# Interleaving convolution and quantisation chunk by chunk, and moving the scale computation ahead of the window's end

### Which function is being tuned?

```python
def act_quant(x):
    scale = 127.0 / jnp.clip(jnp.max(jnp.abs(x), axis=-1, keepdims=True), 1e-05)
    return jnp.clip(jnp.round(x * scale), -128, 127) / scale
def bit_linear(x, w):            # weights rounded to -1, 0, 1 times a scale
    xq = x + jax.lax.stop_gradient(act_quant(x) - x)
    wq = w + jax.lax.stop_gradient(weight_quant(w) - w)
    return jnp.einsum('bsd,hd->bsh', xq, wq)
...
x = _layernorm(x + attention(x, key_tokens, value_tokens))
h = bit_linear(x, w1)                       # 1024 -> 4096
h = depthwise_conv1d(h.transpose(0, 2, 1), conv_w, conv_b).transpose(0, 2, 1)
h = jax.nn.silu(h)
x = _layernorm(x + bit_linear(h, w2))       # 4096 -> 1024
```

### Which lines change?

Four things are done. The convolution of chunk k for window w+1 is emitted right before the quantisation of chunk k for window w, instead of eight and eight; GpSimd's closing add of the convolution follows the quantisation. `emit_finals` for window w+1 is emitted between the two halves of the tail of window w, with its small tiles in other PSUM columns and in two sets of `bsml` columns. The SiLU and maximum are emitted after the matmuls of an octet, so those of the last 16 chunks stand before the tail. The row broadcast in `emit_sprep` uses pA in place of pC.

```diff
-        O("gpsimd", lambda g, hc=hc: g.tensor_tensor(
-            hc_buf[:, hc * TW:(hc + 1) * TW], ca[hc % 2][:],
-            ca3[hc % 2][:], ALU.add),
...
+        st["conv_p2"].append((w, hc, c2_ok, c3_ok))
+
+    def emit_conv_adds():
+        for (w, hc, c2_ok, c3_ok) in st["conv_p2"]:
+            O("gpsimd", lambda g, hc=hc: g.tensor_tensor(
+                hc_buf[:, hc * TW:(hc + 1) * TW], ca[hc % 2][:],
+                ca3[hc % 2][:], ALU.add),
+                W(c2_ok, c3_ok,
+                  st["hc_last"][hc] if st["hc_last"] is not None else None,
...
     for w in range(nW):
         sc.mark(f"win{w}")
-        s2_ok, rh2_ok, dbg_ok = emit_finals(w)
+        s2_ok, rh2_ok, dbg_ok = st["nxt"]
...
         for ks in octets:
+            for k in ks:
+                if w + 1 < nW:
+                    emit_conv_chunk(w + 1, k)
+                emit_quant_chunk(w, k, s2_ok, dbg_ok, hq_cnt, hc_last)
+                emit_conv_adds()
+            emit_mm4_octet(w, ks, hq_cnt, mm4_done)
             flush_silu()
-            for k in ks:
-                emit_quant_chunk(w, k, s2_ok, dbg_ok, hq_cnt, hc_last)
-            if w + 1 < nW:
-                for hc in ks:
-                    emit_conv_chunk(w + 1, hc)
-            emit_mm4_octet(w, ks, hq_cnt, mm4_done)
...
         emit_mm4_c1n1(w, mm4_done)
         emit_tail_c0(w, yld, rh2_ok, mm4_done)
+        if w + 1 < nW:
+            st["nxt"] = emit_finals(w + 1)
         yld = O("sync", lambda s, w=w: s.dma_start(
             out=y_win[:],
             in_=y_sc[TW * w + 128:TW * w + 256, :]),
             W(lastB["ywin"], last["y"]), "qyl", 16)
         emit_tail_c1(w, yld, rh2_ok, mm4_done)
         lastB["hq"] = sc.cur("pe")
-        lastB["S2"] = sc.cur("ve")
-        flush_silu()
         if w + 2 < nW:
             win_loads[w + 2] = emit_win_loads(w + 2)
             s_oks[w + 2] = emit_sprep(w + 2)
```

More of the change, by code:

```diff
@@ L684, in build_core @@
                                "row2", "ywin", "bsml_ac",
-                               "Srow0", "Srow1", "S0", "S1", "pA2",
+                               "Srow0", "Srow1", "S0", "S1", "pA2", "pbt",
                                "mslot0", "mslot1", "mslot2", "mslot3")}
@@ L739, in emit_sprep @@
         srow_ok = sc.cur("ve")
-        O("tensor", lambda t, wb=wb: t.matmul(pC[:, 0:TW + 2], ones_f1[:],
+        O("tensor", lambda t, wb=wb: t.matmul(pA[:, 512:512 + TW + 2], ones_f1[:],
                                               Srow[wb][:], start=True, stop=True),
-          W(srow_ok, lastB["pC"]), "pe")
-        O("vector", lambda v, wb=wb: v.tensor_copy(S_sb[wb][:], pC[:, 0:TW + 2]),
+          W(srow_ok, lastB["pA1"]), "pe")
+        O("vector", lambda v, wb=wb: v.tensor_copy(S_sb[wb][:],
+                                                   pA[:, 512:512 + TW + 2]),
           W(sc.cur("pe"), lastB[f"S{wb}"], sc.cur("ve")), "ve")
-        lastB["pC"] = sc.cur("ve")
+        lastB["pA1"] = sc.cur("ve")
         lastB[f"Srow{wb}"] = sc.cur("ve")
@@ L755, in build_core @@
     octets = [list(range(o, min(o + 8, h32))) for o in range(0, h32, 8)]
-    st = {"hq_prev": None, "dbg_gate": None, "pend_silu": [], "i32ac": [None, None]}
+    st = {"hq_prev": None, "dbg_gate": None, "pend_silu": [], "conv_p2": [], "i32ac": [None, None]}
     def emit_conv_chunk(w, hc):
@@ L803, in emit_conv_chunk @@
         c2_ok = sc.cur("ve")
-        O("gpsimd", lambda g, hc=hc: g.tensor_tensor(
-            hc_buf[:, hc * TW:(hc + 1) * TW], ca[hc % 2][:],
-            ca3[hc % 2][:], ALU.add),
[L807 to L814, removed]
+        st["conv_p2"].append((w, hc, c2_ok, c3_ok))
[6 more added lines that the diff above has]
+                  st["hc_last"][hc] if st["hc_last"] is not None else None,
+                  st["dbg_gate"] if w == 1 else None,
+                  sc.cur("gp")), "gp")
+            lastB[f"ca{hc % 2}"] = sc.cur("gp")
+            lastB[f"ca3{hc % 2}"] = sc.cur("gp")
+            if hc % gsz == gsz - 1:
+                st["pend_silu"].append((w, hc // gsz))
+        st["conv_p2"] = []
     def emit_silu_group(w, gq):
@@ L829, in emit_finals @@
     def emit_finals(w):
+        b0 = 8 * (w % 2)
         O("vector", lambda v: v.reduce_max(
@@ L833, in emit_finals @@
         mbuf_ok = sc.cur("ve")
+        pbt = (258, 770)
         for c in range(2):
             O("tensor", lambda t, c=c: t.transpose(
-                pC[:, 128 * c:128 * (c + 1)], mbuf[:, 128 * c:128 * (c + 1)],
+                pB[:, pbt[c]:pbt[c] + 128], mbuf[:, 128 * c:128 * (c + 1)],
                 identf[:]),
-                W(mbuf_ok, lastB["pC"]) if c == 0 else (),
+                W(mbuf_ok, lastB["pbt"]) if c == 0 else (),
                 "pe" if c == 1 else None)
         lastB["m8"] = sc.cur("pe")
[L841 to L846, removed]
+        for c in range(2):
+            O("vector", lambda v, c=c, b0=b0: v.reduce_max(
+                bsml[:, b0 + c:b0 + c + 1], pB[:, pbt[c]:pbt[c] + 128],
+                axis=AX.X),
+                W(sc.cur("pe"), lastB["bsml_ac"], sc.cur("ve"))
+                if c == 0 else W(sc.cur("ve")), "ve")
+        lastB["pbt"] = sc.cur("ve")
+        O("vector", lambda v, b0=b0: v.tensor_scalar(
+            bsml[:, b0:b0 + 2], bsml[:, b0:b0 + 2], 1e-5, None, ALU.max),
           W(sc.cur("ve")), "ve")
-        O("vector", lambda v: v.tensor_scalar(bsml[:, 2:4], bsml[:, 0:2],
-                                              m2s_col[:], None, ALU.mult),
+        O("vector", lambda v, b0=b0: v.tensor_scalar(
+            bsml[:, b0 + 2:b0 + 4], bsml[:, b0:b0 + 2],
+            m2s_col[:], None, ALU.mult),
           W(sc.cur("ve"), wst["wq_col_ok"]), "ve")
         rh2_ok = sc.cur("ve")
-        O("vector", lambda v: v.reciprocal(bsml[:, 4:6], bsml[:, 0:2]),
+        O("vector", lambda v, b0=b0: v.reciprocal(bsml[:, b0 + 4:b0 + 6],
+                                                  bsml[:, b0:b0 + 2]),
           W(sc.cur("ve")), "ve")
-        O("vector", lambda v: v.tensor_scalar(bsml[:, 4:6], bsml[:, 4:6],
-                                              127.0, None, ALU.mult),
+        O("vector", lambda v, b0=b0: v.tensor_scalar(
+            bsml[:, b0 + 4:b0 + 6], bsml[:, b0 + 4:b0 + 6],
+            127.0, None, ALU.mult),
           W(sc.cur("ve")), "ve")
@@ L858, in emit_finals @@
         for c in range(2):
-            O("tensor", lambda t, c=c: t.transpose(
-                pC[0:1, 256:384], bsml[:, 4 + c:5 + c], identf[:]),
-                W(sc2_ok, lastB["pC"]), "pe")
+            O("tensor", lambda t, c=c, b0=b0: t.transpose(
+                pA[0:1, 256:384], bsml[:, b0 + 4 + c:b0 + 5 + c], identf[:]),
+                W(sc2_ok, lastB["pA0"]) if c == 0 else W(sc.cur("ve")), "pe")
             O("vector", lambda v, c=c: v.tensor_copy(
-                row2[0:1, 128 * c:128 * (c + 1)], pC[0:1, 256:384]),
+                row2[0:1, 128 * c:128 * (c + 1)], pA[0:1, 256:384]),
                 W(sc.cur("pe"), lastB["row2"] if c == 0 else None,
                   sc.cur("ve")), "ve")
-            lastB["pC"] = sc.cur("ve")
-        O("tensor", lambda t: t.matmul(pC[:, 0:TW], ones_f1[:], row2[:],
+        O("tensor", lambda t: t.matmul(pA[:, 0:TW], ones_f1[:], row2[:],
                                        start=True, stop=True),
-          W(sc.cur("ve"), lastB["pC"]), "pe")
+          W(sc.cur("ve")), "pe")
         lastB["row2"] = sc.cur("pe")
-        O("vector", lambda v: v.tensor_copy(S2_sb[:], pC[:, 0:TW]),
+        O("vector", lambda v: v.tensor_copy(S2_sb[:], pA[:, 0:TW]),
           W(sc.cur("pe"), lastB["S2"], sc.cur("ve")), "ve")
-        lastB["pC"] = sc.cur("ve")
+        lastB["pA0"] = sc.cur("ve")
         s2_ok = sc.cur("ve")
@@ L952, in emit_ln2_store @@
                 W(sc.cur("ve")), "ve")
-        O("vector", lambda v: v.bn_aggr(bsml[:, 4:6], bnst2[:, 0:6 * nbn]),
+        O("vector", lambda v, b0=b0: v.bn_aggr(bsml[:, b0 + 4:b0 + 6],
+                                               bnst2[:, 0:6 * nbn]),
           W(sc.cur("ve")), "ve")
-        O("scalar", lambda s: s.activation(bsml[:, 6:7], bsml[:, 5:6],
-                                           AF.Sqrt, bias=epsc[:]),
+        O("scalar", lambda s, b0=b0: s.activation(bsml[:, b0 + 6:b0 + 7],
+                                                  bsml[:, b0 + 5:b0 + 6],
+                                                  AF.Sqrt, bias=epsc[:]),
           W(sc.cur("ve"), consts_ok, sc.cur("ac")), "ac")
         lastB["bsml_ac"] = sc.cur("ac")
-        O("vector", lambda v: v.reciprocal(bsml[:, 8:9], bsml[:, 6:7]),
+        O("vector", lambda v, b0=b0: v.reciprocal(bsml[:, b0 + 7:b0 + 8],
+                                                  bsml[:, b0 + 6:b0 + 7]),
           W(sc.cur("ac"), sc.cur("ve")), "ve")
-        O("vector", lambda v: v.tensor_mul(bsml[:, 10:11], bsml[:, 4:5],
-                                           bsml[:, 8:9]),
+        O("vector", lambda v, b0=b0: v.tensor_mul(bsml[:, b0 + 5:b0 + 6],
```

(33 more changed lines are left out.)

### Where does the old version spend its time?

The page is one execution under the profiler, slowest core; times in us unless marked ns, Lnnn a source line. Parts: engine busy times, 40 slices in busy tenths (PEclk is TensorE's granted clock), DMA queues, the critical chain, the costliest instruction groups (busy, mean ns, idle before and its releaser), DMA issues.

```text
span 4453.4 us, 53954 instructions; the slowest of 8 cores (4432.2 to 4453.4 us)
## 1 busy us (share of the span) xinstructions
PE 2461.8 (55%) x14308; PEld 1414.8 (32%) x14308; DVE 2278.1 (51%) x4767; ACT 1291.4 (29%) x2288; POOL 899.6 (20%) x1329
## 2 busy tenths in 40 slices
PE   3466667777777777724454454445454454544454
PEld 2233334444444444412232222223222222322231
DVE  2355445555555555325555555555555555555555
ACT  0111111111111111114443344334334433433442
POOL 1111100000000000003232233223222322322232
PEclk9788778888888888867777677777677677867777
DMA  6733222222222222050000000000000000000000
GB/s 105 151 95 93 85 68 67 67 66 68 67 68 67 66 64 63 23 179 1 24 1 24 24 10 15 24 24 1 24 24 24 1 24 24 6 20 24 24 1 34
DMA packets 174255, 204.98 MB, mean 46 GB/s; under 512 B 111456, under 2 KB 127872, under 8 KB 172928
## 3 DMA queue, kind: packets, MB, share of 16 engines
q1 hardware_dynamic: 144752, 117.61, 8.8%
q0 software_dynamic: 29200, 83.90, 7.5%
HBM read 159.52 MB, written 58.74 MB: 49 GB/s over the span
## 4 chain that ended last, share of the span: by engine, by line
DVE 40%; PE 21%; ACT 13%; issue 11%; DMA 8%; another core or an unknown queue 2%; DVEq 2%; POOL 2%; ACTq 0%; POOLq 0%; SPq 0%
PE pA L556 10%; ACT ca L785 7%; DVE hc_buf L891 6%; DVE ca L797 6%; DVE i32tr L894 5%; DVE mg L822 5%; PE pB L493 5%; DVE htr L779 4%; DMA wtmp<-w 3%; ACT hc_buf L818 3%; DVEq L86 2%; DMA kbt<-k 2%; DVE g_sb L506 1%; PE pC L479 1%
## 5 line engine op out<-in xcount | busy, mean ns | idle before, releaser
L768 PE MATMUL pB<-yqTw,W1T 128*128 128x258 bf16 x2816 | 475.2, 328 | 613.4 <-DVE htr L779 610.2
L493 PE MATMUL pB<-xT_sb,KT 128*128 128x256 bf16 x4096 | 587.0, 292 | 160.2 <-ACT g_sb L502 159.2
L804 POOL TENSOR_TENSOR hc_buf<-ca 128x256 f32<-128x256 f32 x512 | 370.7, 724 | 1175.9 <-DVE ca L797 1146.5
L768 PEld LDWEIGHTS pB<-yqTw,W1T 128*128 128x128 bf16 x2816 | 304.9, 114 | 782.4 <-issue 698.9
L888 POOL TENSOR_TENSOR hc_buf<-hc_buf,S_sb 128x256 f32<-128x256 f32 x512 | 370.6, 724 | 674.7 <-DVE S_sb L871 601.3
L898 ACT ACTIVATE hq_sb<-i32tr,m256c 128x256 bf16<-128x256 int32 x512 | 261.1, 510 | 812.5 <-DVE i32tr L894 809.0
L797 DVE SCALAR_TENSOR_TENSOR ca<-htr,cwb_sb,ca 128x256 f32<-128x256 f32 x512 | 248.1, 485 | 475.1 <-ACT ca L785 475.1
L493 PEld LDWEIGHTS pB<-xT_sb,KT 128*128 128x128 bf16 x4096 | 389.5, 104 | 272.8 <-issue 174.6
L556 PE MATMUL pA<-V_sb,g_sb 128*128 128x512 bf16 x2048 | 470.5, 394 | 0.0
L246 POOL DMA_DIRECT2D wtmp<-w x256 | 137.6, 538 | 1581.8 <-DVE wqb L311 1181.3
L785 ACT ACTIVATE ca<-htr,cwb_sb 128x256 f32<-128x256 f32 x512 | 308.4, 602 | 409.8 <-DVE htr L779 405.2
(11 more groups left out here) (118 smaller groups left out, 2459.3 us busy)
## 6 DMA issues: line engine op xcount, KB each, us to landing
wtmp<-w POOLq DMA_DIRECT2D x256, 256.0 KB, 3.1
x_sb<-x SPq DMA_DIRECT2D x16, 1024.0 KB, 7.8
y_sc<-y_sb SPq DMA_DIRECT2D x16, 1024.0 KB, 5.3
y_win<-y_sc SPq DMA_DIRECT2D x32, 512.0 KB, 3.3
out<-y_win SPq DMA_DIRECT2D x32, 512.0 KB, 2.7
kbt<-k POOLq DMA_DIRECT2D x32, 256.0 KB, 4.0
V_sb<-v POOLq DMA_DIRECT2D x1, 8192.0 KB, 57.2
yqT_sc<-yqT_sb SPq DMA_DIRECT2D x32, 256.0 KB, 2.6
```

Source lines behind the costliest of these rows:

```text
L493: O("tensor", lambda t, ss=ss, j=j, lo=lo, hi=hi: t.matmul(pB[:, lo:hi], KT[:, j * S + 128 * ss: j * S + 128 * (ss + 1)], xT_sb[:, j * TA: ...
L768: r = t.matmul(mp[:, lo:hi], W1T[:, j * H + 128 * hc: j * H + 128 * (hc + 1)], yqTw[wb][:, j * (TW + 2):(j + 1) * (TW + 2)], start=(j == 0 ...
L804: O("gpsimd", lambda g, hc=hc: g.tensor_tensor(hc_buf[:, hc * TW:(hc + 1) * TW], ca[hc % 2][:], ca3[hc % 2][:], ALU.add), W(c2_ok, c3_ok, ...
```

### How fast was the old version?

| what | value |
|---|---|
| time, median of 2 runs | 4451.14 us (4450.91 to 4451.36) |
| the profiled execution's own time | 4454.92 us |
| its span, slowest core | 4453.4 us |
| busy share PE, VectorE, ScalarE, GpSimd | 55%, 51%, 29%, 20% |
| chain that ended last: VectorE, PE, ScalarE, issue | 40%, 21%, 13%, 11% |
| one window of the feed-forward stage | 154.1 us (stretch 3156.7 to 3310.8) |
| busy in that window: PE, VectorE, ScalarE, GpSimd | 74.64, 84.04, 62.26, 46.33 us |
| granted TensorE clock in that window | 0.71 |
| SiLU over 16 chunks (L818), one | 3.62 us |
| maximum over 16 chunks (L822), mean of one | 7026 ns |

### What did the forecast say?

VectorE's order, with its waits for ScalarE and GpSimd, was taken to bound the feed-forward stage. Per window, 16 us gained in octets, 14.5 lost at their ends and 1 gained in the tail gave about 3, times 15: 4410 us, range 4335 to 4550.

### Faster or slower?

The edit cost 3.3% of the run time.

The changed kernel takes 4605.6 us (median of 11 runs, 4596.65 to 4676.67) against 4453.11 us for the kernel before beside it (10 runs). The ratio of the means is 1.0327 (4611.0 to 4465.1 us), 95% interval 1.0286 to 1.0367: slower by about 146 us. These means leave out the run at 4676.67 us, a slow one: the cores of one die show a lower granted clock in it than those of the other. The forecast was 4410 us in a range of 4335 to 4550.

The account below looks back on a forecast made before the run.

Parts of the forecast that it names:

- Rounding takes 0.29 us when GpSimd doesn't work beside it: VectorE's quantisation in the feed-forward stage: both roundings should take 0.29 us, against 0.76 to 0.84 us beside GpSimd.
- 2.7 us a chunk, 21.5 us an octet, a gain of about 16 us a window: Interleaved octets on VectorE: 1.9 us convolution plus 0.8 us quantisation a chunk; an octet 5.9 us shorter than 27.4 us.
- About 7.3 us at each of two octet ends, 14.5 us a window: Octet ends: VectorE idles while TensorE does late W2, then W1 matmuls; two of four ends uncovered, 14.5 us lost a window.
- The exposed matmuls double, an octet end costs 13 us, the time is 4580 us: Open octet ends: TensorE, idle between chunks, gets 1.2 GHz; some 130 us net loss; slower by over 2% given 0.20.
- 1 us gained: Window tail: scale computation fills the 6.2 us reload wait, but next window's first operations stand open 5 to 7 us.
- The middle SiLU: Mid-window: SiLU and maximum, 10.7 us, cover the wait at two of four octet ends; the octet after already rounds fast.
- within 2%: Whole kernel: time within 2% of the kernel before, chance 0.62.

### Why was the prediction wrong?

The forecast was 4410 us, 40 us faster; the kernel became about 146 us slower (4605.6 us, ratio 1.0327, interval 1.0286 to 1.0367). The large gain and the large loss that it named both took place, and for the reasons given. What failed is the sum: it set a gain of 16 us a window against losses of 13.5 us. Every term was too kind, the gain by 5.9 us and the losses by 7 us, so that a loss of 10 us a window came out where a gain of 3 stood.

**Main cause of the measured outcome: the next octet's W1 products stand on TensorE behind W2 matmuls that wait for the current octet's last quantised chunk, and VectorE runs dry there.** In the kernel before, the octet's last chunk was quantised about 9 us before TensorE reached these matmuls, and VectorE had convolutions of products made ahead and then the next octet's quantisation to do while TensorE worked. Interleaved, the last quantised chunk is VectorE's last work of the octet. VectorE's wait for the W1 product rose from 1.4 us to 294 us in all, about 9.1 us at each of 30 octet ends. With only the W2 matmuls moved behind the first three W1 products of the next octet, this wait was 43 us in all and the kernel took 4363.06 us (ratio to the kernel before 0.977, 0.974 to 0.980). Its feed-forward stage took 249.8 us less than the changed kernel's, although the granted clock over the stage was 0.67 in both.

So the change holds two gains and one loss, read from the feed-forward stage of the profiles. The early scale computation and SiLU alone, with the octets as before: -35 us (ratio 0.991, 0.990 to 0.993). The interleaving with W2 matmuls out of the way: another -71 us. The place of the W2 matmuls: +250 us. The sum is +144 us.

Step by step, with means over the windows:

- **"Rounding takes 0.29 us when GpSimd doesn't work beside it"**: right, both roundings fell from 0.47 and 0.43 us on average to 0.31 us.
- **"2.7 us a chunk, 21.5 us an octet, a gain of about 16 us a window"**: the term that was furthest off. A chunk took 2.88 us, an octet 22.8 to 23.0 us, and four octets gained 10.1 us (101.9 to 91.8). What GpSimd no longer costs the roundings it costs the convolution's multiply-add in part: its mean rose from 485 to 601 ns, a cost that the forecast didn't have. With GpSimd's add cut to half of the tokens (which leaves half of a sum out), so that its scaling ends 0.27 us earlier, the multiply-add took 488 ns, a chunk 2.74 us and the stage 58 us less, 3.9 us a window. The rest is the step from 2.7 to 2.74 us, 32 times a window.
- **"About 7.3 us at each of two octet ends, 14.5 us a window"**: the mechanism was right and the size too small, 9.1 us on average and 18.1 us a window. The term took the W2 matmuls at 2.4 GHz (3.6 us for sixteen), but TensorE had stood idle for 9.8 us before them and was granted 1.2 GHz: 5.2 to 6.4 us. With the W1 products computed twice and TensorE kept busy up to the W2 matmuls by work whose result is not used, sixteen took 3.61 us, the wait was 7.21 us, and the stage took 51 us less.
- **"The exposed matmuls double, an octet end costs 13 us, the time is 4580 us"**: the forecast's strongest way to the other side. It came close to the measured time by luck. An end cost 9.1 us and not 13, and the clock's part of the whole is 51 us; the rest of the distance came from the octets and the tail, which it left as they were. It also blamed idleness between chunks: with the W1 products computed twice the granted clock was 0.87 through the octet and the kernel no faster (ratio 1.035, 1.030 to 1.039). What those two runs tell apart is the idle stretch right before the W2 matmuls.
- **"1 us gained" in the tail**: the part from the last convolution to the next window's first chunk went from 40.0 to 41.2 us, 2.2 us worse than forecast. The scale computation did go into the wait for the reload (6.2 us), but the next window's tokens were then waited for in the open (5.4 us in the window taken apart), and so was its first W1 product (1.4 us): together what the forecast had, 5 to 7 us. It missed that VectorE waits 1.2 us longer for the last SiLU, which had run beside the tail's last operations. It also took the row broadcast as hidden before, where VectorE had already waited 1.5 us for it.
- **The middle SiLU** was taken as unchanged. It costs 1.2 us more a window: ScalarE loads its function table there (1.28 us) after quantisation has ended, where before it did so during the tail.

In sum: 5.9 us too much gained in the octets, 3.6 us too little lost at their ends, 2.2 us in the tail, 1.2 us at the SiLU. The error of the forecast was to subtract two large terms with a small difference, each worked out for its best case. A gain and a loss of 14 to 16 us a window, each uncertain by a third, do not give "within 2%" with a chance of 0.62.

### What carries over to other kernels?

Before interleaving two phases on one engine, ask what the other engines' in-order queues hold between them: work that depends on the last piece of a phase should be emitted a few pieces after the next phase's independent work, or everything behind it waits too. Here that one placement decided between 3% slower and 2% faster. And take durations for work that will follow an idle stretch from rows that follow an idle stretch, not from the same instruction in a dense one.

### What did the runs show of the hardware?

- **VectorE's multiply-add with two inputs in SBUF ended 0.28 to 0.29 us after the GpSimd scaling that ran beside it, and no earlier.** GpSimd's scaling ended at 3096.31 us (3095.58 + 0.73) and the multiply-add at 3096.59 us, after 0.62 us; with an overlap of only 0.08 us it took 0.48 us. The eviction from PSUM (0.43 us) ran beside GpSimd's add without growing. The Trainium skill, "SBUF — State Buffer", section "Who interferes with whom", says that a VectorE instruction with two SBUF inputs contends with a GpSimd instruction that reads SBUF; the trace agrees (601 ns on average beside GpSimd, 488 ns with GpSimd's work shortened).
- **TensorE's granted clock fell in a stretch without work even after an octet at a high clock.** After an octet at 0.87 and 9.73 us of idleness, sixteen W2 matmuls took 6.42 us, the first of them at 1.2 GHz; after an octet at 0.98 with the gap filled, 3.61 us at 2.4 GHz. It fell between the chunks of the changed kernel too: early in an octet a W1 product of eight matmuls took 1.05 us, later 1.88 us, and the octet's granted clock was 0.65. Holding the clock by filling the gap gained 51 us, moving the matmuls five times as much.
